# GpSimd takes the first products, the low parts go by chunk, and twelve Toeplitz blocks are read back from a table of taps

### Which function is being tuned?

```python
def xattn(k, v, q, ssm_kernel, D, head_dim):          # k = v = context, q = layernorm(x)
    kv = einsum('bhil,bhjl->bijhl', k_, v_)           # products of two rows of one head
    y = irfft(rfft(kv, n=2L) * rfft(ssm_kernel, n=2L))[..., :L]   # causal convolution over l
    out = y + kv * D[None, None, None, :, None]       # skip factor of each head
    return einsum('bijhl,bhil->bjhl', out, q_)

def ffn(h):                                           # h = layernorm(x), 1024 rows of 256
    x = w_norm * (h * rsqrt(mean(h * h) + eps))
    w_topk, sel = top_k(softmax(x @ w_router), 4)     # 32 experts, at most 128 rows each
    y = (silu(buf @ w_gate) * (buf @ w_up)) @ w_down  # per expert, hidden width 176
    out = sum of y times w_topk over the 4 choices
    sh = silu(x @ sw_gate) * (x @ sw_up) @ sw_down    # shared expert, hidden width 704
    return h + out + sigmoid(x @ w_shared_gate) * sh

x = x + tanh(g_xattn) * xattn(ctx, ctx, layernorm(x), ...)
x = x + tanh(g_ffn) * ffn(layernorm(x))
```

### What does the change do?

GpSimd forms the products of the first four heads, where VectorE did, and twelve heads' skip additions go away. A table of 16 rows (128 zeros, then 256 taps) is loaded; VectorE adds the skip factor to each row's first tap; the table is stored to memory, and the Toeplitz blocks of heads 4 to 15 are read back from it with overlapping rows. For this the context's order within 128 is reversed on the host. The first four heads keep blocks from memory and diagonals, now on the reversed identity. The low parts are formed in eleven pieces by chunk, of which two stand before the last GpSimd sum and nine after the count of choices; a chunk of the shared expert waits for its own pieces only. GpSimd sums eight pairs of units and not seven, ScalarE normalises three batches of the first four and not two, TensorE begins with 40 transposes of the identity, and the second residual's base and gains are formed later. The diff, without most of the declarations:

```diff
     NP = E // 2
     SLOTS, OWN = 7, 4
     RX, RY = 8, 4
+    WARM = 40
+    OWN_Q = 3
     CH = -(-FS // P)
     rows_of = lambda i: min(P, FS - i * P)
 
...
 
 
         sgu_raw = wgu[:].rearrange("p r n c f -> p (r n c f)")[:, 0:4 * FS].rearrange("p (c f) -> p c f", c=2)
+        taps_home = slot_hot[:].rearrange("p b k s -> p (b k s)").bitcast(F32)[0:NHEAD]
+        taps_sb = taps_home[:, 0:P + L]
+        taps_skip = taps_home[:, P + L:P + L + 1]
         toep_flat = toep[:].rearrange("p h l -> p (h l)")
         kv_flat = kv[:].rearrange("p k n e -> p (k n e)")
         xe = toep_flat[:, 0:RX * D].rearrange("p (n d) -> p n d", d=D)
         ye = toep_flat[:, RX * D:(RX + RY) * D].rearrange("p (n d) -> p n d", d=D)
         aT = toep_flat[0:HALF, (RX + RY) * D:(RX + RY) * D + 4 * P].rearrange("p (u c t) -> p u c t", u=2, c=2)
         CHUNK = NE * QH * NC
-        diag = kv_flat[:, 4 * CHUNK:4 * CHUNK + NHEAD * P].rearrange("p (h t) -> p h t", h=NHEAD)
+        diag = kv_flat[:, 4 * CHUNK:4 * CHUNK + QH * P].rearrange("p (h t) -> p h t", h=QH)
+        turned = kv_flat[:, 4 * CHUNK + QH * P:4 * CHUNK + (QH + 1) * P]
         back = kv_flat[:, 0:B * TOPK * D].rearrange("p (t k d) -> p t k d", t=B, k=TOPK)
         sg = kv_flat[:, B * TOPK * D:B * TOPK * D + 2 * QT].rearrange("p (u t) -> p u t", u=2)
         GU, DN = 4 * 2 * F, 2 * 2 * D
...
         B_ACC = (bank[4], bank[5])
 
         PAIRS = LAST // 2
-        on_pool = (2, 4, 6, 8, 10, 12, 14)
+        on_pool = (3, 4, 6, 7, 9, 10, 12, 14)
         by_pool = lambda w: sum(u < w for u in on_pool)
         by_dve = lambda w: w - by_pool(w)
 
...
         def _(sp):
             sp.dma_start(x_sb[:, 0:GB], x[:, 0:GB]).then_inc(in_x[0], 16)
             sp.dma_start(ctxT[:, 0, 0], ctx[0, :, 0]).then_inc(in_ctx[0], 16)
+            sp.dma_start(taps_sb, taps).then_inc(in_taps, 16)
+            sp.dma_start(taps_skip, skip[0:1].rearrange("o h -> h o")).then_inc(in_taps, 16)
             sp.dma_start(toep[:, 0:2], ker[:, 0:2]).then_inc(in_toep[0], 16)
             sp.dma_start(toep[:, 2:QH], ker[:, 2:QH]).then_inc(in_toep[1], 16)
             sp.dma_start(ctxT[:, 0, 1:], ctx[0, :, 1:]).then_inc(in_ctx[1], 16)
+            sp.dma_start(x_sb[:, QB:B], x[:, QB:B]).then_inc(in_x[2], 16)
+            sp.wait_ge(taps_ready, 1)
+            sp.dma_start(t_dram, taps_sb).then_inc(taps_stored, 16)
+            sp.wait_ge(taps_stored, 16)
             for n in range(1, HC):
-                sp.dma_start(toep[:, n * QH:(n + 1) * QH], ker[:, n * QH:(n + 1) * QH]).then_inc(in_toep[n + 1], 16)
-            sp.dma_start(x_sb[:, QB:B], x[:, QB:B]).then_inc(in_x[2], 16)
+                sp.dma_start(toep[:, n * QH:(n + 1) * QH], bass.AP(
+                    tensor=t_dram.tensor, offset=t_dram.offset + n * QH * (P + L) + 1,
+                    ap=[[1, P], [P + L, QH], [1, L]])).then_inc(in_toep[n + 1], 16)
             sp.dma_start(ctxT[:, 1], ctx[1]).then_inc(in_ctx[2], 16)
             sp.dma_start(wn_row[:], w_norm_row).then_inc(in_norm, 16)
             sp.dma_start(wnc[:], w_norm.rearrange("(p c) -> p c", c=2)).then_inc(in_small, 16)
...
             sp.dma_start(sdn[0:FS - whole * P, whole], sw_down[whole * P:FS]).then_inc(in_sdn, 16)
             w_load(sp, 2)
             w_load(sp, 3)
-            sp.wait_ge(pool_step, 3)
+            sp.wait_ge(pool_step, 4)
             sp.dma_start(y_dram.rearrange("(p r) d -> p r d", p=P),
                          zeros.unsqueeze(1).broadcast_to((P, TOPK * B, D))).then_inc(y_zeroed, 16)
-            sp.wait_ge(split_lo, 4)
+            sp.wait_ge(split_lo, 2 * CH - 1)
             w_load(sp, 0)
             w_load(sp, 1)
 
...
             nc.gpsimd.memset(ident[:], 0.0).then_inc(pool_step, 1)
             nc.gpsimd.memset(before[:], 0.0).then_inc(pool_step, 1)
             nc.gpsimd.memset(ones[:], 1.0).then_inc(consts, 1)
-            pool.wait_ge(pool_step, 2)
+            nc.gpsimd.memset(turned, 0.0).then_inc(pool_step, 1)
+            pool.wait_ge(pool_step, 3)
+            nc.gpsimd.affine_select(out=turned, in_=turned, compare_op=ALU.not_equal, fill=1.0, base=1 - P,
+                                    pattern=[[1, P]], channel_multiplier=1).then_inc(turned_ready, 1)
             nc.gpsimd.affine_select(out=ident[:], in_=ident[:], compare_op=ALU.not_equal, fill=1.0, base=0,
                                     pattern=[[-1, P]], channel_multiplier=1).then_inc(consts, 1)
             nc.gpsimd.affine_select(out=before[:], in_=before[:], compare_op=ALU.is_ge, fill=1.0, base=0,
...
 
             def add_skip(n):
                 pool.wait_ge(in_toep[n], 16)
-                heads = slice(2 * n, 2 * n + 2) if n < 2 else slice(QH * (n - 1), QH * n)
+                heads = slice(2 * n, 2 * n + 2)
                 pool.wait_ge(diag_ready, heads.stop)
                 nc.gpsimd.tensor_tensor(toep[:, heads, 0:P], toep[:, heads, 0:P], diag[:, heads], ALU.add).then_inc(skip_added, 1)
 
             def pairs(g, hc, parts):
                 for n in parts:
-                    pool.wait_ge(in_ctx[2 if g else 1], 16)
+                    pool.wait_ge(in_ctx[2 if g else min(hc, 1)], 16)
                     if g * HC + hc >= KR:
                         pool.wait_ge(unit_done, (g * HC + hc - KR + 1) * QH)
                     product(nc.gpsimd, g, hc, n, kv_ready)
 
-            def low_part(i):
+            def low_part(v):
+
                 pool.wait_ge(split_hi, 1)
-                c, n = divmod(i, 2)
-                f = slice(n * FS, (n + 1) * FS)
-                nc.gpsimd.tensor_tensor(sgu[1][:, c, f], sgu_raw[:, c, f], sgu[0][:, c, f].bitcast(F32),
-                                        ALU.subtract).then_inc(split_lo, 1)
+                m = rows_of(v)
+                starts = (v * P, FS + FS % P + v * P) if m == P else (v * P,)
+                for f0 in starts:
+                    f = slice(f0, f0 + (P if m == P else 2 * m))
+                    nc.gpsimd.tensor_tensor(sgu[1][:, :, f], sgu_raw[:, :, f], sgu[0][:, :, f].bitcast(F32),
+                                            ALU.subtract).then_inc(split_lo, 1)
 
             def sum_units(w):
 
...
                     y_dram, bass.IndirectOffsetOnAxis(ap=row_to[:, e:e + 1], axis=0), ye[:, e % RY], None,
                     bounds_check=TOPK * B * P - 1, oob_is_err=False).then_inc(y_out[e % RY], 16)
 
+            pairs(0, 0, (0, 1, 2))
             add_skip(0)
+            pairs(0, 1, (0,))
             add_skip(1)
-            pool.wait_ge(kv0_ready, 3)
-            for hc in range(1, HC):
+            pairs(0, 1, (1, 2))
+            for hc in range(2, HC):
                 pairs(0, hc, (0, 1, 2))
-                add_skip(hc + 1)
-            pool.wait_ge(skip_added, HC + 1)
-            sum_units(2)
+            pool.wait_ge(skip_added, 2)
+            pairs(1, 0, (0, 1, 2))
+            sum_units(3)
             sum_units(4)
-            pairs(1, 0, (0, 1, 2))
+            pairs(1, 1, (0, 1, 2))
             sum_units(6)
-            pairs(1, 1, (0, 1, 2))
-            sum_units(8)
+            sum_units(7)
             pairs(1, 2, (0, 1, 2))
+            sum_units(9)
             sum_units(10)
             pairs(1, 3, (0, 1, 2))
+            sum_units(12)
             low_part(0)
-            low_part(1)
-            sum_units(12)
-            low_part(2)
-            low_part(3)
             sum_units(14)
             count_choices(0)
+            for v in range(1, CH):
+                low_part(v)
             scale_rows(0)
             token_numbers(0)
             scale_rows(1)
...
         def _(act):
             A = nc.scalar.activation
             act.dma_start(x_sb[:, GB:QB], x[:, GB:QB]).then_inc(in_x[1], 16)
-            act.dma_start(skip_sb[:], skip).then_inc(in_skip, 16)
+            act.dma_start(skip_sb[:], skip[:, 0:QH]).then_inc(in_skip, 16)
             bc = lambda ap, n: bass.AP(tensor=ap.tensor, offset=ap.offset, ap=[[0, P], [1, n]])
             act.dma_start(gates[:, 0:1], bc(g_xattn, 1)).then_inc(in_gates, 16)
             act.dma_start(gates[:, 1:2], bc(g_ffn, 1)).then_inc(in_gates, 16)
 
             def diagonal(heads):
                 for h in heads:
-                    A(diag[:, h], ident[:], ACT.Copy, scale=skip_sb[:, h:h + 1]).then_inc(diag_ready, 1)
+                    A(diag[:, h], turned, ACT.Copy, scale=skip_sb[:, h:h + 1]).then_inc(diag_ready, 1)
 
             def root(g):
                 gs = slice(QB * g, QB * (g + 1))
...
 
             def normalise(g):
                 act.wait_ge(rq_ready, g + 1)
-                for b in range(QB * g, QB * g + (GB if g == 0 else QB)):
+                for b in range(QB * g, QB * g + (OWN_Q if g == 0 else QB)):
                     A(q_sb[:, b], x_sb[:, b], ACT.Identity, bias=nbq[:, b:b + 1], scale=rq[:, b:b + 1]).then_inc(q_ready, 1)
 
             def transposed_out(g):
...
 
             act.wait_ge(dve_step, 3)
             A(primed[:, 1:2], primed[:, 0:1], ACT.Sqrt)
```

(78 more changed lines are left out.)

### What did one profiled run look like?

One profiled execution on the slowest core, in us unless ns is written; L12 is line 12 of the kernel. 1 busy time (PEld: TensorE's weight loads), 2 busy tenths in 40 slices (PEclk: granted clock), 3 DMA queues, 4 the chain that ended last, 5 costly groups with the idle time before them and its releaser, 6 DMA issues.

```text
span 206.0 us, 2939 instructions
## 1 busy us (share of the span) xinstructions
PE 180.0 (87%) x888; PEld 139.1 (68%) x888; DVE 117.3 (57%) x298; ACT 81.5 (40%) x193; POOL 126.9 (62%) x140
## 2 busy tenths in 40 slices
PE   0299499978869999989999999899999998999990
PEld 0266376645657887777777777677777776888870
DVE  0858979999997959443253332223333222138895
ACT  2470664009525756013463444244344432811110
POOL 3289999999998252277787777777777435200000
PEclk9999999999999999999999999999999999999998
DMA  5899999800049986033599999989733211299602
GB/s 137 306 405 379 275 303 386 303 14 2 0 148 292 308 293 220 1 93 111 139 296 319 299 308 317 319 262 315 260 104 107 89 39 50 64 339 348 216 0 102
DMA packets 21262, 42.58 MB, mean 207 GB/s; under 512 B 3078, under 2 KB 14283, under 8 KB 21248
## 3 DMA queue, kind: packets, MB, share of 16 engines
q1 hardware_dynamic: 17600, 34.05, 50.1%
q0 software_dynamic: 3072, 8.08, 12.7%
q10 hardware_dynamic: 576, 0.27, 0.6%
HBM read 32.22 MB, written 10.49 MB: 207 GB/s over the span
## 4 chain that ended last, share of the span: by engine, by line
PE 57%; POOL 19%; DVE 13%; DMA 5%; issue 4%; ACT 0%; DVEq 0%; POOLq 0%; ACTq 0%
PE banks L1089 14%; PE banks L1010 12%; PE banks L1110 11%; PE banks L1023 8%; POOL kv L262 6%; POOL sgu_lo L302 4%; DMA y_scratch<-toep,row_to 3%; POOL prod L310 3%; PE banks L1077 3%; DVE x_sb L873 3%; PE banks L1101 3%; PE banks L924 2%; DMA x_sb<-in_x 2%; POOL toep L346 2%; POOL y_scratch L351 2%
## 5 line engine op out<-in xcount | busy, mean ns | idle before, releaser
L351 POOL DMA_INDIRECT y_scratch<-toep,row_to x32 | 33.4, 1044 | 16.5 <-ACT toep L499 9.4
L346 POOL DMA_INDIRECT toep<-z_scratch,row_of x32 | 31.4, 982 | 17.1 <-DVE row_of L715 7.6
L775 DVE TENSOR_TENSOR act_u<-act_g,banks 128x176 f32<-128x176 f32 x32 | 10.8, 338 | 41.7 <-ACT act_g L493 41.7
L924 PE MATMUL banks<-kv,toep 128*128 128x384 f32 x64 | 27.3, 510 | 5.5 <-DVE prod L621 3.9
L1089 PE MATMUL banks<-wgu,xeT 128*128 128x352 f32 x80 | 27.0, 460 | 0.0
L1023 PE MATMUL banks<-sdn,sa 128*128 128x256 f32 (+1 forms) x96 | 23.0, 382 | 0.7 <-DVE sa L760 0.7
L1110 PE MATMUL banks<-wdn,toep 88*128 88x256 f32 x80 | 20.8, 382 | 1.7 <-DVE toep L781 1.0
L499 ACT ACTIVATE toep<-banks 128x256 f32<-128x256 f32 x32 | 12.3, 384 | 24.0 <-PE banks L1110 14.7
L262 POOL TENSOR_TENSOR kv<-ctxT 128x512 f32<-128x512 f32 x21 | 21.3, 1041 | 0.6 <-DVE kv L262 0.6
L781 DVE COPY toep<-banks 88x256 f32<-88x256 f32 x32 | 13.5, 421 | 13.6 <-PE banks L1101 13.6
L1023 PEld LDWEIGHTS banks<-sdn,sa 128*128 128x128 f32 (+1 forms) x96 | 17.8, 189 | 4.1 <-DVE sa L760 1.2
(11 more groups left out here) (130 smaller groups left out, 330.8 us busy)
## 6 DMA issues: line engine op xcount, KB each, us to landing
wgu<-in_w_gate_up SPq DMA_DIRECT2D x10, 704.0 KB
kv<-in_w_gate_up SPq DMA_DIRECT2D x6, 704.0 KB
y_scratch<-xnT SPq DMA_DIRECT2D x1, 4096.0 KB, 25.5
kv<-y_scratch SPq DMA_DIRECT2D x8, 512.0 KB, 7.2
wdn<-in_L_ffn_w_down SPq DMA_DIRECT2D x10, 352.0 KB
kv<-in_L_ffn_w_down SPq DMA_DIRECT2D x6, 352.0 KB
toep<-in_L_xattn_ssm_kernel SPq DMA_DIRECT2D x3, 512.0 KB, 8.9
wgu<-in_sw_gate_up SPq DMA_DIRECT2D x2, 704.0 KB, 10.1
```

The costliest lines, as they stand in the source:

```text
L346: nc.gpsimd.indirect_dma_start(xe[:, e % RX], None, z_dram, bass.IndirectOffsetOnAxis(ap=row_of[:, e:e + 1], axis=0)).then_inc(in_xe[e % R ...
L351: nc.gpsimd.indirect_dma_start(y_dram, bass.IndirectOffsetOnAxis(ap=row_to[:, e:e + 1], axis=0), ye[:, e % RY], None, bounds_check=TOPK * ...
L775: V.tensor_tensor(act_u[:, e % 2], act_g[:, e % 2], bank[e % 2][:, F:2 * F], ALU.mult).then_inc(a_ready, 1)
L924: T.matmul(o, toep[:, h, 0:P], pairs, start=True, stop=False)
```

### How long did it take before?

| | before |
|---|---|
| median of 3 runs | 210.29 us (208.17 to 211.03) |
| profiled execution, its own time | 207.91 us |
| its span in the trace | 206.0 us |
| granted TensorE clock, mean | 0.995 |
| busy: TensorE, VectorE, ScalarE, GpSimd | 180.0, 117.3, 81.5, 126.9 us |
| share of the chain that ended last: TensorE, GpSimd, VectorE, DMA | 57%, 19%, 13%, 5% |

### What did the forecast say?

The prediction took the attention stage, roughly the first 62 us with VectorE and GpSimd both full, as the bound; about 3 of 4.5 us won there stay, so 210.3 - 3.1 = 207.2 us, 8 in 10 between 203.3 and 211.8.

### Did it help?

Slower: a run takes 1.9% more time than it did.

| | before | changed |
|---|---|---|
| median | 209.8 us of 4 runs | 213.82 us of 4 runs (212.49 to 214.71) |
| ratio of the times | | 1.0191, 95% interval 1.0098 to 1.0285 |
| profiled execution, its own time | 207.91 us | 214.71 us |
| its span in the trace | 206.0 us | 212.9 us |
| granted TensorE clock, mean | 0.995 | 0.958 |

The kernel became slower by about 2%. The profiled execution is the slowest of the four; the other three had a mean clock of 0.970 to 0.978.

The account below looks back on a forecast made before the run.

Parts of the forecast that it names:

- The start: Before the first multiply: about 2.5 us of delay against 2 to 3 us taken off; multiply at about 13.8 instead of 14.35.
- The steady part: VectorE in the attention stage: loses one sum, 1.21 us, gains, 1.08 us and a follower, perhaps 1 us waits: about 4 us.
- The gap at the second shared chunk: TensorE: chunk 1's low part stands behind the choice count, so chunk 1 starts near 58 with a gap of 2 us or so.
- The forecast of 3 us kept: From shared chunk 0 to the gather: of 4.5 us about 3 stay, gather from 86.48 to about 83.5, experts follow.
- The end of the transfers: Expert loads and row stores wait for the last low part, near 63 us instead of 58.5; may end after old gather time.
- strongest rival: Late expert loads and row stores, delayed also by taps' round trip, outlast old gather time: about 214 us; slower 0.10.

### Why was the prediction wrong?

The main cause: the change puts nine of eleven low-part pieces behind the count of choices, so the last one ends near 65.4 us instead of 58.5. The loads of the first two expert pairs wait for it, since they overwrite what it reads. In the same queue stand three more pairs and the stores of the normalised rows, and the gather needs those stores. The second store, issued at 75.66 us, takes 13.7 us to land. The first gather therefore starts at 90.25 us instead of 86.48, although the row numbers are there at 86.57. With nothing but the expert weights' slots and the order of loads and stores changed, the same store lands after 3.5 us, the gather follows the row numbers at 86.00 us, and the kernel takes 209.18 us, 0.9933 of the kernel before, where the changed kernel takes 213.82 us, 1.0191 of it. The late low parts alone, put in the kernel before, take it to 218.46 us, the median of four runs from 214.17 to 221.62; there they also make the row numbers late.

Point by point:

- The start. The prediction had the wait for taps and skip factors eat nearly all that the moved products free, and the first multiply at 13.8 us. It came at 14.16 (before: 14.35), so this step held but for 0.4 us.
- The steady part. About 4 us were forecast for VectorE. Its last sum starts 2.45 us earlier (57.74, before 60.19). The sum and the gains did leave; but the prediction took off 1 us of waits, and VectorE's waits for units grew from 1.40 us to 1.40 + 0.93 + 2.00. Ahead of the 2.00 us TensorE itself had stood 0.62 us for products from GpSimd; what opened the rest is not shown.
- The gap at the second shared chunk. It was seen coming, with 2 us or so and chunk 1 near 58 us. It is 2.90 us, and chunk 1 starts at 60.58. Behind it the clock is half: 0.51 of full from 62 to 65 us. The forecast of 3 us kept was mis-sized too: at the row numbers 0.6 us are lost instead. With the stores ahead of the late loads the same gap was followed by full clock, and the row numbers came at 85.52 us, where they came at 86.00 before: so the gap alone left about 0.5 us. GpSimd had stood idle for 2.31 us just ahead of the count of choices, and the two pieces that chunk 1 waits for take 1.4 us. With all low parts ahead of the count, TensorE stood 4.14 us for the count instead (210.93 us). With chunk 1's pieces alone ahead of the last sum, and the stores ahead of the late loads, it stood 0.19 us, and the ratio went from 0.9933 to 0.979 (206.4 us).
- The end of the transfers, the step that failed and decides the sign. The prediction named it as its strongest rival, with 214 us, and gave a slowdown of over 2% one chance in ten; in its sum the wait for them stood at nothing. It let the low parts end near 63 us and the transfers in time for a gather at 83.5. The low parts ended at 65.4, and the store landed so late that the gather came 3.7 us behind the row numbers. From the first late load to the gather pass 24.9 us, in the trace of the change as in that of the kernel before with late low parts (24.7). By that figure, as an estimate, even the prediction's own 63 us would have put the gather at 88, behind the old 86.48. The kernel before had only some 3 us of room: there the second store was issued at 74.75 us and landed 8.2 us later, at about 83.
- One reason given with that rival was false: the taps' round trip does not delay these transfers, since the DMA engines move nothing from 50 to 65 us in the changed kernel. So its 214 us comes near the measured time partly by luck: the half clock, which is part of the loss, is not in it.
- The clock was left out of the sum. TensorE stands 2.54 us for the first gathered rows, and from 93 to 103 us it gets 0.50 of full clock and does 22 matmuls where the kernel before did 49. With 26 transposes in the gap the clock stayed at 1.00, with 50 matmuls in that stretch, so the fall goes with the gap in these two executions. In them the last scatter comes 2.2 us earlier; the medians, 213.13 and 213.82 us, don't part.

The Trainium skill's page "TensorE: Matmul & The Clock Gate", section "Part 1: The HAM clock gate (the "warmup" mystery)", says that the clock is at 1.2 GHz when the engine has been idle and at 2.4 GHz when it has been busy. The trace agrees on the two levels: 0.50 and 1.00 in the stretches named. It does not bear out the second half everywhere: from 93 to 103 us TensorE was busy for 9.74 of the 10 us, and the granted clock stayed at 0.50.

The Trainium skill's page "DMA: Bandwidth & Descriptors", section "Queues, rings and completion order", says that on each DMA engine a queue's descriptors are consumed in the order of its ring. The runs agree: the store issued at 75.66 us behind the late loads landed after 13.7 us, and the store issued at 75.16 us with the loads of the last two pairs put behind it landed after 3.5.

### What carries over to other kernels?

When work is put off because its own consumer can wait, list everything else that waits for it: here a load that overwrites its input, and whatever stands behind that load in the same queue. A store that gates the next stage belongs ahead of bulk loads which are needed later, and its room is read from the trace: when it lands (about 83 us in the kernel before) against when its consumer is otherwise ready (86.5). And work that is put off is put off by as little as its consumer allows: moving the 1.4 us of work for one chunk ahead of a stretch in which GpSimd had been idle closed a wait of 2.90 us.

### What was not expected of the hardware?

The same 2.90 us gap near 58 us did not always cost clock: in the profiled execution of the change the granted clock was 0.51 from 62 to 65 us, in that of the kernel with the stores ahead it was 1.00 from 62 to 64. Behind the gap ahead of the experts the half clock lasted 10 us, with TensorE busy for 9.74 of them.
